# Value products, softmax sums and neighbour marks of an attention and graph kernel, rearranged

### Which function is being tuned?

```
# 8 batches, 100 queries, 1444 context rows (a mask picks some), 512 channels, 32 heads of 16
Q = (x @ Wq.T + bq); K = (ctx @ Wk.T + bk); V = (ctx @ Wv.T + bv)      # split in heads
attn = softmax(where(mask != 0, Q.K / sqrt(16), -inf))
x = layernorm(x + (attn @ V) @ Wo.T + bo) * g + b                      # 8 x 100 x 512
# a graph on the 512 channels, each a point in 1444 dimensions
d2 = sq[:, None] + sq[None, :] - 2 * ctx.T @ ctx                       # 512 x 512 per batch
idx = top_k(-d2, 8)
for i in range(4):                                                     # side is 4 x 100 x 100
    p = leaky_relu(x)
    x = (side[i] @ p + sum over the 8 neighbours of side[i] @ p[:, idx]) / 9 + x
```

### Which lines change?

- Value products: the weights of a head are 32 columns, 16 of them its values and 16 zeros, placed so that two heads add up in 32 output rows of one bank. The sums of the probabilities are made by as many matmuls again, with a selector of constants as weights, in a second bank. The reciprocal is taken over 128 rows and 100 columns, and spread to the channels with four float32 products.
- The compaction product, the sums product, the widened reciprocals in two float16 parts and one copy of ScalarE go.
- Neighbour marks: the replaced values stay in the array of distances; ScalarE scales them to marks, and TensorE adds the identity while it transposes, into float32 banks.
- The distances of the upper triangle read the square sums from PSUM; the mirrored part still reads a copy.
- Bands 0 and 1 of the strips are done in two halves of six tiles. The context loads 2 and 3 are converted behind the key and value tiles of their own batch instead of at the end of the one before. The next x is turned among the strips, in another bank. All four parts of the next queries are made ahead of the spread.

```diff
-TAKEN = -3e38
+TAKEN = -2.0 ** 120
 VC = 32
+PAIRS = 8
+COPIES = VC // PAIRS
...
+        half = TILES // 2
+        runs = [(0, 0, half), (1, 0, half), (0, half, TILES), (1, half, TILES), (2, 0, TILES), (3, 0, TILES)]
+        work = [(r, i) for r, (k, i0, i1) in enumerate(runs) for i in range(i0, i1)]
...
+            pool.memset(sum_pick[:], 0.0).then_inc(picks_made, 1)
+            pool.wait_ge(picks_made, 1)
+            for i in range(PAIRS):
+                pool.memset(sum_pick[:, i, i * COPIES:(i + 1) * COPIES], 1.0 / O_UP)
+            for t in range(KC):
+                for q in range(GH):
+                    for e in range(2):
+                        r0, c0 = q * VC + (2 * t + e) * COPIES, q * VC + e * HD
+                        pool.tensor_copy(spread_pick[:, t, c0:c0 + HD], ident[:, r0:r0 + 1].to_broadcast([P, HD])).then_inc(picks_made, 1)
...
-                    pool.wait_ge(pv_done[1], before + s)
-                    pool.tensor_copy(v_cur[:, :, 0:HD], v_stash[:, bass.ds(s, 1), :].rearrange("p t (h d) -> p (t h) d", d=HD)).then_inc(v_cur_ready, 1)
+                    pool.wait_ge(pv_done, before + s)
+                    pool.tensor_copy(v_cur[:].rearrange("p (u x) (y d) -> p u (x y) d", x=2, y=2)[:, :, 0::3, :],
+                                     v_stash[:, bass.ds(s, 1), :].rearrange("p t (u e d) -> p (t u) e d", e=2, d=HD)).then_inc(v_cur_ready, 1)
...
-                    sc.activation(adjT[:, t, :], adj_banks[t % 2][:, 0:D // 2].bitcast(F16), ACT.Copy).then_inc(adjT_ready, 1)
+                    sc.activation(adjT[:, t, :], adj_banks[t % 2][:], ACT.Copy).then_inc(adjT_ready, 1)
...
+                if not first:
+                    convert(b, range(2, LOADS))
                 if not last:
                     split_queries(b + 1)
-                if not first:
-
-                    sc.wait_ge(near_ready, b * KC)
+                if first:
+                    x_turned(1)
...
                 sc.wait_ge(sq_done, b + 1)
+                sc.wait_ge(near_ready, b * KC + 1)
                 sc.activation(sq_half[:], psA[:], ACT.Copy).then_inc(sq_ready, 1)
                 with sc.Fori(0, n) as s:
 
-                    sc.wait_ge(pv_done[1], before + s)
+                    sc.wait_ge(pv_done, before + s)
                     sc.activation(mask_cur[:], mask_col[:, bass.ds(s * B + b, 1)], ACT.Copy).then_inc(mask_cur_ready, 1)
...
+                def marks(i):
+                    sc.wait_ge(marked_ready, b * KC + i + 1)
+                    sc.activation(adj[:, i, :], near[:, i, :], ACT.Copy, scale=1.0 / TAKEN).then_inc(adj_ready, 1)
+
                 if not first:
-                    sc.wait_ge(comp_done, b)
-                for e in range(2):
-
-                    sc.wait_ge(pv_done[e], before + n)
-                    sc.activation(pv[:, e, :], psK[e][:, 0:KC * L], ACT.Copy).then_inc(pv_ready, 1)
-                if not last:
-                    x_turned(b + 1)
-                sc.wait_ge(comp_done, b + 1)
-                if not first:
-                    sc.wait_ge(ctxn32_ready, b)
-                sc.activation(weighted, psA[:, 0:KC * L], ACT.Copy).then_inc(weighted_ready, 1)
-                if not last:
-                    convert(b + 1, range(2, LOADS - 1))
+                    sc.wait_ge(adjT_done, b * KC)
+                for i in range(KC - 1):
+                    marks(i)
+
+                sc.wait_ge(pv_done, before + n)
+                sc.activation(weighted, psK[0][:, 0:KC * L], ACT.Copy).then_inc(weighted_ready, 1)
+                marks(KC - 1)
 
                 sc.wait_ge(ctxn32_ready, b + 1)
                 if not first:
...
-                    convert(b + 1, range(LOADS - 1, LOADS))
...
-                def result():
-
-                    tiles = None
-                    v.wait_ge(sums_done, b + 1)
-                    v.reciprocal(rec[:], psS[0][0:L, 0:NH]).then_inc(rec_ready, 1)
-                    v.wait_ge(rec_ready, b + 1)
-                    if not first:
-                        v.wait_ge(spread_done, b)
-                    leads, rests_of = (rec_wide[:, e, :].rearrange("p (h d) -> p h d", d=HD) for e in range(2))
-                    v.tensor_scalar(leads, rec[:].unsqueeze(2).to_broadcast([L, NH, HD]), REC_UP, None, ALU.mult).then_inc(rec_wide_ready, 1)
-                    v.wait_ge(rec_wide_ready, b * 2 + 1)
-                    v.scalar_tensor_tensor(rests_of, rec[:].unsqueeze(2).to_broadcast([L, NH, HD]), REC_UP, leads,
-                                           ALU.mult, ALU.subtract).then_inc(rec_wide_ready, 1)
-                    if not last:
-                        tiles = tiles_of(v, b + 1)
-                    v.wait_ge(spread_done, b + 1)
-                    if not first:
-                        v.wait_ge(ctxn_hi_ready, b)
-                    v.wait_ge(weighted_ready, b + 1)
-                    v.tensor_tensor(ctxn32, weighted, psS[0][:, 0:KC * L], ALU.mult).then_inc(ctxn32_ready, 1)
...
+                def distances(i):
+
+                    lower = i * P
+                    if i:
+                        o = (0, 0, P, 0)[i]
+                        v.wait_ge(sq_ready, b + 1)
+                        v.tensor_tensor(near[:, i, 0:lower], psG[i // (KC - 1)][:, o:o + lower], sq_half[:, 0:lower], ALU.subtract)
+                    v.tensor_tensor(near[:, i, lower:D], strips[i], psA[:, lower:D], ALU.subtract).then_inc(near_ready, 1)
+
+                def select(i):
+
+                    v.wait_ge(near_ready, b * KC + i + 1)
+                    carried(v, 2 * i)
+                    v.max(near8[:, i, :], near[:, i, :]).then_inc(near8_ready, 1)
+                    v.wait_ge(near8_ready, b * KC + i + 1)
+                    carried(v, 2 * i + 1)
+                    v.match_replace(near[:, i, :], near8[:, i, :], near[:, i, :], TAKEN).then_inc(marked_ready, 1)
+
+
+                v.wait_ge(mirror_done, b * 2 + 2)
+                v.wait_ge(strip_ready, b * KC + KC)
+                v.wait_ge(sq_done, b + 1)
+                distances(0)
+                select(0)
+                for i in range(1, KC):
+                    distances(i)
+                select(1)
+                select(2)
+
+                v.wait_ge(sums_done, b + 1)
+                v.reciprocal(rec[:], psK[1][:, 0:L]).then_inc(rec_ready, 1)
+                select(3)
+                v.wait_ge(spread_done, b + 1)
                 if not first:
-                    v.wait_ge(adjT_done, b * KC)
-                v.wait_ge(sq_ready, b + 1)
-                for i in range(KC):
-                    lower = i * P
-                    if i == KC - 1 and not last:
-
-                        tiles = result()
-                    if i:
-                        v.wait_ge(mirror_done, b * 2 + (1 if i < KC - 1 else 2))
-                        o = (0, 0, P, 0)[i]
-                        v.tensor_tensor(near[:, 0:lower], psG[i // (KC - 1)][:, o:o + lower], sq_half[:, 0:lower], ALU.subtract)
-                    v.wait_ge(strip_ready, b * KC + i + 1)
-                    v.tensor_tensor(near[:, lower:D], strips[i][:], sq_half[:, lower:D], ALU.subtract).then_inc(near_ready, 1)
-                    v.wait_ge(near_ready, b * KC + i + 1)
-                    carried(v)
-                    v.max(near8[:], near[:]).then_inc(near8_ready, 1)
-                    v.wait_ge(near8_ready, b * KC + i + 1)
-                    carried(v)
-                    v.match_replace(marked[:], near8[:], near[:], TAKEN).then_inc(marked_ready, 1)
-                    v.wait_ge(marked_ready, b * KC + i + 1)
-
-                    v.scalar_tensor_tensor(adj[:, i, :], marked[:], TAKEN, ident_wide[:, D - P - i * P:2 * D - P - i * P],
-                                           ALU.is_equal, ALU.add).then_inc(adj_ready, 1)
-                if last:
-                    result()
+                    v.wait_ge(ctxn_hi_ready, b)
+                v.wait_ge(weighted_ready, b + 1)
+                v.tensor_tensor(ctxn32, weighted, psS[0][:, 0:KC * L], ALU.mult).then_inc(ctxn32_ready, 1)
+                v.wait_ge(ctxn_hi_ready, b + 1)
+                v.tensor_tensor(ctxn[1][:].rearrange("p t l -> p (t l)"), ctxn32, ctxn[0][:].rearrange("p t l -> p (t l)"),
+                                ALU.subtract).then_inc(ctxn_ready, 1)
...
-                    dst = adj_banks[t % 2][:, 0:D // 2].bitcast(F16)
+                    dst = adj_banks[t % 2]
+                    nc.tensor.matmul(dst[:, t * P:t * P + P], ident_16[:], ident_16[:], start=True, stop=False, skip_group_check=True)
                     for i in range(KC):
-                        last = nc.tensor.transpose(dst[:, i * P:i * P + P], adj[:, i, t * P:t * P + P], ident_16[:])
+                        last = nc.tensor.matmul(dst[:, i * P:i * P + P], adj[:, i, t * P:t * P + P], ident_16[:],
+                                                start=False, stop=i == KC - 1, skip_group_check=True)
                     last.then_inc(adjT_done, 1)
...
```

(120 more changed lines are left out.)

33 lines of the change are left out of this document (8 added, 25 removed).

### What does the profiler show before the change?

The page is one execution under the profiler, slowest core; times in us unless marked ns, Lnnn a source line. Parts: engine busy times, 40 slices in busy tenths (PEclk is TensorE's granted clock), DMA queues, the critical chain, the costliest instruction groups (busy, mean ns, idle before and its releaser), DMA issues.

```text
span 587.6 us, 14890 instructions
## 1 busy us (share of the span) xinstructions
PE 532.2 (91%) x5480; PEld 393.4 (67%) x5481; DVE 412.1 (70%) x841; ACT 244.8 (42%) x452; POOL 186.0 (32%) x154
## 2 busy tenths in 40 slices
PE   2997699999799999999979997999799979999876
PEld 1676577667587677766757675767675767767655
DVE  3558786967877654686788668876877598855644
ACT  5164467314554227741454235422562156423521
POOL 9300232906070023190607151624254243401000
PEclk9998989999999999999989998999899999999969
DMA  8920003302112000321211213020303030000000
GB/s 287 331 86 2 0 2 109 104 31 71 51 53 82 0 14 0 104 81 54 62 56 39 96 17 102 28 107 14 104 28 107 0 118 16 0 1 15 1 0 16
DMA packets 18660, 35.10 MB, mean 60 GB/s; under 512 B 1660, under 2 KB 1760, under 8 KB 18636
## 3 DMA queue, kind: packets, MB, share of 16 engines
q1 hardware_dynamic: 18444, 34.73, 18.2%
q10 hardware_dynamic: 192, 0.05, 0.0%
HBM read 33.14 MB, written 1.64 MB: 59 GB/s over the span
## 4 chain that ended last, share of the span: by engine, by line
PE 67%; DVE 16%; issue 12%; ACT 3%; DVEq 1%; ACTq 1%; POOLq 0%; POOL 0%
PE psK L1073 9%; PE psS L1073 9%; PE psB L1054 8%; PE psK L1186 6%; PE psA L1042 4%; PE psK L1195 4%; PE psS L1327 4%; DVE tile_max L844 3%; DVE near L922 3%; PE psS L1281 2%; DVE marked L928 2%; PE psS L1216 2%; PE psK L1293 2%; DVE lre L775 1%; PE psA L1247 1%
## 5 line engine op out<-in xcount | busy, mean ns | idle before, releaser
L420 POOL TENSOR_TENSOR ctx_lo<-ctx,ctx_hi 128x1536 f16<-128x1536 f32 (+2 forms) x35 | 90.0, 2597 | 0.0
L478 POOL TENSOR_TENSOR diag<-strip,ident_half 128x128 f32<-128x128 f32 x32 | 17.7, 558 | 150.8 <-ACT strip L537 150.8
L545 ACT ACTIVATE u_hi<-psA 128x400 f16<-128x400 f32 x28 | 14.1, 504 | 97.2 <-PE psA L1042 97.2
L1073 PE MATMUL psK<-ctx_hi 128*128 128x512 f16 (+1 forms) x154 | 50.2, 326 | 0.2
L1073 PE MATMUL psK<-ctx_hi,ctx_lo 128*128 128x512 f16 (+1 forms) x154 | 50.2, 326 | 0.0
L1073 PE MATMUL psK<-ctx_lo,ctx_hi 128*128 128x512 f16 (+1 forms) x154 | 50.2, 326 | 0.0
L782 DVE TENSOR_TENSOR u_lo<-psA,u_hi 128x400 f16<-128x400 f32 x28 | 16.1, 575 | 47.2 <-ACT u_hi L545 47.2
L654 ACT ACTIVATE probs<-psS,mask_cur 128x400 f32<-128x400 f32 x72 | 39.9, 595 | 11.9 <-PE psS L1285 11.9
L488 POOL TENSOR_TENSOR rstd<-moments,power 100x1 f32<-100x1 f32 x8 | 4.4, 555 | 127.6 <-DVE moments L950 127.6
L844 DVE TENSOR_REDUCE tile_max<-psS 100x4 f32<-100x512 f32 x48 | 30.9, 686 | 16.1 <-PE psS L1216 15.5
L1073 PE MATMUL psS<-ctx_hi 128*128 128x384 f16 (+1 forms) x154 | 38.4, 272 | 0.0
(11 more groups left out here) (310 smaller groups left out, 1441.2 us busy)
## 6 DMA issues: line engine op xcount, KB each, us to landing
ctx<-in_ctx SPq DMA_DIRECT2D x23, 768.0 KB, 4.7
ctx<-in_ctx SPq DMA_DIRECT2D x7, 512.0 KB
xq<-in_x SPq DMA_DIRECT2D x8, 200.0 KB
xr<-in_x SPq DMA_DIRECT2D x8, 200.0 KB
out<-pts SPq DMA_DIRECT2D x8, 200.0 KB
ctx<-in_ctx SPq DMA_DIRECT2D x21, 72.0 KB
k_stash<-in_L_xattn_Wq SPq DMA_DIRECT2D x1, 1024.0 KB, 11.3
k_stash<-in_L_xattn_Wk SPq DMA_DIRECT2D x1, 1024.0 KB, 13.5
```

The costliest lines, as they stand in the source:

```text
L420: pool.tensor_tensor(ctx_lo[0:rows, i + t0:i + t1, :], landing(c, o)[0:rows, t0:t1, :], ctx_hi[0:rows, i + t0:i + t1, :], ALU.subtract).th ...
L1073: last = nc.tensor.matmul(strip_banks[k % 2][:, 0:D - k * P], left[:, c, k * P:k * P + P], right[:, c, k * P:D], start=i + j == 0, stop=False)
```

### How fast was the old version?

| what | value |
|---|---|
| time, median of 3 (lowest to highest) | 590.02 us (589.41 to 591.23) |
| profiled execution: its own time | 589.37 us |
| its span | 587.6 us |
| TensorE matmul busy | 532.2 us (91%) |
| TensorE weight load busy | 393.4 us (67%) |
| VectorE busy | 412.1 us (70%) |
| ScalarE busy | 244.8 us (42%) |
| GpSimd busy | 186.0 us (32%) |
| mean granted TensorE clock | 0.974 of full |
| chain that ended last | TensorE 67%, VectorE 16%, issue 12%, ScalarE 3% |

### Did it help?

Slower: a run takes 4.4% more time than it did.

| what | before | after |
|---|---|---|
| time, median | 589.82 us (4 runs) | 616.45 us (4 runs, 613.91 to 618.03) |
| ratio, 95% interval | | 1.0443 (1.0403 to 1.0483) |
| profiled execution: time, span | 589.37, 587.6 us | 616.0, 614.2 us |
| TensorE matmul busy | 532.2 us | 533.6 us |
| VectorE busy | 412.1 us | 364.9 us |

The kernel became 26.6 us slower. TensorE is busy for 1.4 us more and idle for 25.2 us more (614.2 - 533.6 = 80.6 us, against 587.6 - 532.2 = 55.4): the loss is waiting, though VectorE has 47 us less to do.

The account below looks back on a forecast made before the run. VectorE was taken to set the end of the attention stage in five one-tile batches, TensorE with more tiles. 590.0 - 20 (one-tile batches) + 2.5 (more tiles, later waits) + 1.5 (late conversion) = 574 us, range 567 to 584.

Parts of the forecast that it names:

- The late conversion costs 1.5 us in all, since the halved strips hide it.: Context loads two and three, converted behind the key and value tiles: halved strips should hide it, but 1.5 us was added.
- VectorE sets the end of a one-tile batch's attention stage, and the change takes about 4 us out of it, in five batches.: First distances to spread in one-tile batches: VectorE work leaves, saving 4 us in each of five batches, 20 us.
- a net of 4.7: One-tile stretch: marks, cheaper first distance and widening operations saved, less longer reciprocal and last block's distances; about 4.7 us.
- Transposing x and the identity product among the strips give back 0.6 us.: In one-tile batches, this work now lies among the strips and takes 0.6 us from the 4.7 us net.
- Two tiles come out even, three lose 1 us, 2.5 with later waits.: Batches where TensorE sets the end: two tiles even, three lose about 1 us; with later waits, 2.5 us.
- Sums and compaction, 3.5 us: Old sums and compaction products go, 3.5 us a batch, set against selector sums of 1.6 us a tile.
- The strongest way to slower: Starved second strip halves and slowed VectorE, 3 us in each of seven batches, plus selector sums: 594 us; slower had chance 0.08.

### Why was the prediction wrong?

The prediction was 574 us, with 567 to 584 as its range, and the kernel took 616.45 us, 26.6 us (4.4%) slower than before. The main cause of the loss is the rearranged strip stage, the part of a batch in which TensorE makes ctx.T @ ctx and the graph of the batch before. It has three waits of TensorE that the kernel before did not have: 12.3 us for the tail operands, 10.3 us for the row maxima ahead of the second part of the strips, and 6.9 us for the low part of x. With the late conversion, the late tail operands and the halves of the strips all put back, and the rest of the change kept, the kernel took 587.2 us, 29.2 us less. The kernel before took 591.3 us beside it.

So the miss of 42.4 us has two parts. The strip stage was put at 1.5 us and cost 29.2: 27.7 us. The rest of the change was to bring the kernel to 572.5 us and brought it to 587.2: 14.7 us.

- **"The late conversion costs 1.5 us in all, since the halved strips hide it."** This is the step that failed first of all. It looked at one consumer of the converted loads, the strips, and found them supplied. It did not look at what stands behind the conversion in GpSimd's program, the low part of x, for which TensorE now waits up to 1.6 us in six batches; putting the conversion back alone gave 607.0 us, 9.4 us less than the changed kernel. It did not look at what the halves push back in TensorE's program: three tiles that used to run beside the row maxima now stand behind the wait for them. Whole strips do not mend that while the conversion is late: added to the kernel with the tail operands back, they gained 1.5 us, since TensorE then waited for low parts that were not made yet and for the first operand of the graph. And it passed over a small move in the change, the tail operands one graph step later; putting that back alone gave 604.5 us, 11.9 us less.
- **"All four parts of the next queries are made ahead of the spread."** The change has this, and the prediction gave it no price. In seven of eight batches the reciprocal is ready 1.36 us before TensorE begins the spread of it, since the queries stand between. In a one-tile batch it is ready at 318.13 us, and the spread begins at 319.49:

```profile
317.35 0.78 DVE L921 RECIPROCAL rec<-psK 128x100 f32<-128x100 f32 x1 [1.14 <-PE psK L1308]
```

Behind the spread TensorE then has nothing to do: its wait ahead of the output product rose from 2.0 to 9.9 us over the kernel, where half of the queries stood before. No run put these queries back. By that wait, 1.2 us in each of seven batches, they are worth some 8 us, which is an estimate.
- **"VectorE sets the end of a one-tile batch's attention stage, and the change takes about 4 us out of it, in five batches."** Right in mechanism, too large in size. From the first distance to the spread it took 13.7 us before and 10.3 us after (309.20 to 319.49), 3.4 us less where a net of 4.7 was forecast; the 1.36 us that the spread waits behind the queries are about the difference. The first distance fell from 2.77 to 0.69 us, where 0.8 was estimated, and the reciprocal rose from 0.36 to 0.78 us, where 0.5 more was. The stretch from the end of the strips to the end of the output product went from 21.4 to 17.0 us. About 1 us of that was luck, since the prediction has no term for the clock. In the kernel before TensorE was idle for about 2.36 us ahead of the spread in each of the five; in three of them, this one included, the granted clock then fell from 2.4 to 1.2 GHz for a while, and from the start of the spread to the end of the output product these took 5.9 to 7.0 us, against 4.6 and 4.8 us in the two others. With the strip stage as before, the five rounds that begin in a one-tile batch became 0.6, 2.2, 2.2, 3.5 and 2.7 us shorter, 11.2 us where 20 were forecast. (A round goes from one transpose of the row maxima to the next.)
- **"Transposing x and the identity product among the strips give back 0.6 us."** Too small. With the strip stage otherwise as before, the two stretches behind the output product took 15.8 and 25.6 us against 14.3 and 25.05, which is 2.0 us. 0.55 us in the last is what the moved work costs. The other 1.5 us lie between the output product and the first graph product. About 1 us of them stands between the end of the output product and the first key product, 0.9 us before and 2.0 us after; in the three-tile batch of the kernel before, whose output product ran at the full clock, it was already 1.9 us. No run isolated its cause. The other 0.5 us is a longer wait of the first graph product, 1.07 us against 0.57.
- **"Two tiles come out even, three lose 1 us, 2.5 with later waits."** Too small. The round that begins in the three-tile batch took 69.1 us before and 73.3 us with the strip stage as before: 4.2 us more. That of the first batch, with two tiles, took 64.7 and 68.1 us. The selector sums cost about what was put down for them, 1.2 to 1.3 us a tile by the runs without most of them against 1.6. The error is in the credit. Sums and compaction, 3.5 us, were taken as TensorE time won; but the part of the batch behind the last value product is a chain through three engines in which queries filled the gaps, and it became only 1.2 us shorter (8.65 to 7.44 us). Here is that chain in the three-tile batch of the kernel before, then of the kernel after (start us, us, what; single rows of 0.15 us or less are left out without a mark):

```profile
235.32 1.51 PE psK L1293 x64
236.84 0.81 PE psS L1303 x8
237.64 0.78 PE psA L1306 x2
238.42 0.64 PE psS L1303 x8
239.08 0.37 DVE rec L887
...
241.51 0.58 DVE probs L902
242.11 0.55 ACT ctxn_hi L674
242.70 2.79 PE psS L1327 x12
```

```profile
254.38 0.35 PE psK L1304 x16
254.92 0.54 PE psG L1018 x12
...
257.21 0.95 PE psS L1318 x8
258.18 0.58 DVE probs L927
258.79 0.55 ACT ctxn_hi L684
259.38 2.79 PE psS L1327 x12
```

The four query products (L1018, the first of four rows is shown), 2.3 us, did not show in the chain before, where the reciprocals went on beside them; now they stand in it themselves, ahead of the spread (L1318).
- **"The strongest way to slower: the late conversion starves the second halves and slows VectorE, 3 us in each of seven batches, and the sums eat the rest: 594 us."** The direction and a part of the place were right, the mechanism was not: no wait for the second halves shows in the changed kernel. It was given a chance of 0.08.

The loss can be added up from the trace, by rounds. In order they became 7.6, 4.7, 8.1, 1.9, 1.8, 0.5 and 0.8 us longer; 1.1 us more lie before the first transpose of the row maxima and 0.2 us behind the last, 26.7 us in all. The three large ones begin in the first batch (two tiles), the second (one) and the third (three tiles). Why the second lost 4.7 us and the later ones less was not taken apart; a part is the clock, since in the fourth to sixth the kernel before ran the spread or the output product at the lower one.

### What carries over to other kernels?

Where a diff moves work to a later place, list for each moved piece what waits for it and also what stands behind it in the same engine's program, and set each against the slack that the trace shows there; a stage in which the busiest engine has no idle time has none to give. Do the same where it moves work to an earlier place: queries made ahead of the spread kept it waiting, and left a gap behind it. Work that only fills a gap of another engine is worth as much as the gap: three tiles that ran beside the row maxima, moved behind them, left a wait of 1.5 us, nearly as much as new work. Removing products from a chain through several engines shortens it only by what was not filled in the meantime, so take the credit from the chain, not from busy times.

### What did the runs show of the hardware?

- Value and selector products of 128x32 weights and 100 float32 columns run side by side, four to the four groups of output rows: 32 of them take 1.37 us (16 records, which are 8 products, in 0.34 us, by the chain), or 0.043 us a product. The spread's products, with 128x128 weights and as many float32 columns, took 0.24 us each (four in 0.95 us).
- The reciprocal's time goes with its columns: 0.36 us for 32, 0.78 us for 100, or 6.2 ns a column, more than four times the 1.3 ns of the 512-column operations (0.69 us for 512).
- The leaky step at the start of the graph reads pts twice, and in the changed kernel it begins within 0.02 us of a low part on GpSimd. In five of seven batches it took 2.66 us, in the other two 0.68 us; GpSimd's two low parts from there on took about 5.1 us together either way. What decides between the two was not taken apart.
- With the tail operands back at the first graph step, their two float16 scalings took 1.35 and 1.24 us beside GpSimd's addition to x's rows and its low part of x. In the changed kernel, with nothing on GpSimd at that time, they took 0.34 and 0.35 us.

The slower scalings delayed nothing there: 11.9 us were gained in spite of them, since VectorE had over 5 us of idle time behind the first low part (342.96 to 348.22 us in the changed kernel). The Trainium skill, "SBUF — State Buffer", section "Who interferes with whom", counts such scalings (tensor_scalar) among the operations that can take the shared ports; by that rule, the trace agrees.
